# Register reads of the expert stage moved and cut in an attention and mixture-of-experts kernel

## The chip, the cores and the metric

One Trainium2 chip, of which the kernel uses one core. The metric is device time in microseconds (us) from the start to the end of one execution. The kernel before took 573.84 us as the median of three runs (573.4 to 576.78).

## What is computed

Two batches of 1024 rows of width 256 go through two layers: cross attention with 16 heads onto 77 context rows, and then a feed-forward layer with 8 experts, of which each row uses two. Cut to what matters here:

```python
x = x + xattn(layernorm(x), ctx, mask)               # 16 heads, 77 keys
u = layernorm(x)
h = u + layernorm(u) @ attn_w.T
t = layer_norm(h)                                    # 2048 rows of 256
top_vals, top_idx = top_k(t @ gate_w.T, 2)
for e in range(8):                                   # gate, up: 256 -> 1024, down: 1024 -> 256
    oe = (silu(t @ gate_proj[e].T) * (t @ up_proj[e].T)) @ down_proj[e].T
    out = out + comb[:, e:e+1] * oe                  # comb: softmax of the two chosen logits
x = x + h + out
```

All of it is in fp32. In the expert layer each fp32 operand is kept as a high part and a low part (fp32r), and a product is made of three: high by high, high by low, low by high.

## The kernel before

**Two stages.** The first (function `tiles` on every engine, up to about 205 us) takes 16 tiles of 128 rows through attention, normalisation and routing, and writes each row's number into the lists of its two experts. The second (function `experts_`, from about 206 us) takes the lists in blocks of 128 rows, all of one expert. In this input 36 blocks are computed. Which expert a block has is known only at run time, so tables of whole numbers in SBUF say it, and each engine reads an entry into a register of its own with `value_load`. In the program this is a TENSOR_LOAD followed by two rows marked ISA.

**The steps.** `pipeline` writes `experts_` out for a step number `it` = 0, 1, 2, 3, then as a hardware loop of 8 rounds with four steps written out in each (`GATHERS` = 4), and then for what is left. In a round the four steps have `it[1]` = 0, 1, 2, 3; here they are called the first, second, third and fourth step of a round. The loop's first steps are `it` = 4, 8, 12, ..., 32. In one step the engines work on different blocks: a is block `it`, b the block before it, c the one before that, d the third back.

- PE (TensorE): gate and up products of the first half of b (`gate_up(0, ...)`, lines 1346 to 1348, 12 matmuls of 512 columns); eight transposes of c's activations (line 1395); gate and up of b's second half; two transposes of a's gathered rows (line 1365); then the down product of c (24 matmuls of 256 columns, the same three lines with `aT_hi` and `aT_lo`). Ahead of the first half it waits for `tb_lo` of b (`tbl_done`) and for b's weights (`w_ready`); ahead of the down product's first and second half for `aT_lo` (`aTl_done`).
- ACT (ScalarE): silu of b's first half (line 814), `aT_hi` of c twice (line 819), silu of b's second half (line 823), the scaled rows of a (`rows_T`, line 805), then `due_parts`.
- DVE (VectorE): the weighted sum of d (line 1149), `aT_lo` of c twice (line 1157), `act` of b twice (line 1164: up product by silu), `tb_hi` and `tb_lo` of a (`rows_T`, lines 1135 and 1137), then `due_parts`. PE's next step waits for that `tb_lo`.
- POOL gathers rows, and adds the results into the output. SP loads the raw weights of each expert (3 MB, in `LOADS` = 4 pieces of 768 KB) into one of three slots, and then adds one to `raw_ready`.

**Splits.** The raw weights of experts 1 to 7 are split into a high part (ACT, line 798) and a low part (DVE, line 849), six chunks of 128x1024 each. `due_parts` looks up in `due_tab` whether step `it` has to begin a split (three chunks, `EARLY`) and whether step `it - 1` had one to begin, whose last three chunks (`LATE`) then follow. Where an entry is set it reads the expert and the slot from two more tables. An ACT split waits on `raw_ready`, and each DVE chunk on ACT's chunk (`hi_done`). So with nothing due an engine reads two values at the end of its step, with a late part three or four, with an early part four.

```python
for back_, parts in ((1, LATE), (0, EARLY)):
    with eng.If(eng.value_load(due_tab[0:1, bass.ds(n - back_, 1)], min_val=0, max_val=1)):
        expert = eng.value_load(due_expert_tab[...], ...)
        slot = eng.value_load(due_slot_tab[...], ...)
        split(slot, expert, parts)
```

**PE's reads.** PE reads two values at the start of a step (`wait_tab`: how many split chunks have to be done; `parity_tab`: the slot, through `slot_at`), the slot again ahead of b's second half, and the slot of c ahead of the down product: four in a step.

The order of the work is the order in which the code is written, for each engine by itself; there is no scheduler. The program's functions that the change touches follow, with the line numbers of the profile.

Of the kernel before, what the change touches and what calls it, by code (L numbers as in the profile page):

```python
# [161 lines left out]
def xattn_moe(nc, x, ctx, mask, wqT, wkT, wvT, woT, awT, gwT, columns, bv, bo, slot_rows, experts, out):  # L162
    with ExitStack() as stack:
# [102 lines left out]
        due_tab = sb("due_tab", [1, J], I32)  # L266
# [160 lines left out]
        def due_parts(eng, it, split):  # L427

            n = number(it)
            for back_, parts in ((1, LATE), (0, EARLY)):  # L430
                if isinstance(n, int) and not 1 <= n - back_ < BLOCKS:
                    continue
                with eng.If(eng.value_load(due_tab[0:1, bass.ds(n - back_, 1)], min_val=0, max_val=1)):
                    expert = eng.value_load(due_expert_tab[0:1, bass.ds(n - back_, 1)], min_val=1, max_val=EXPERTS - 1)
                    slot = eng.value_load(due_slot_tab[0:1, bass.ds(n - back_, 1)], min_val=0, max_val=SLOTS - 1)
                    split(slot, expert, parts)
# [8 lines left out]
        def _(sp):  # L445
# [49 lines left out]
            for e in range(1, EXPERTS):  # L495
# [10 lines left out]
                sp.sem_inc(raw_ready, 1)  # L506
# [211 lines left out]
        def _(act_e):  # L718
# [88 lines left out]

            def experts_(it, only=None):
                a, b, c = back(it, 0), back(it, 1), back(it, 2)
                has = member(only)  # L810
                if has(b):
# [16 lines left out]
                if number_is(it, 2):  # L828
                    act_e.wait_ge(due_done, 1)
                if has(c):  # L830
                    due_parts(act_e, it, split)
# [6 lines left out]
        def _(dve):  # L838
# [276 lines left out]
            def due_tables():  # L1115
# [7 lines left out]
                with nc.allow_low_precision(reason="one of seven is not 0: a whole number under 8"):  # L1123
                    step(nc.vector.tensor_reduce(due_tab[:, :], due_at[:, :, 0:EXPERTS - 1], AX_X, ALU.add),
                         nc.vector.tensor_reduce(due_expert_tab[:, :], due_of[:, :, 0:EXPERTS - 1], AX_X, ALU.add))
# [12 lines left out]

            def experts_(it, only=None):
                a, b, c, d = (back(it, lag) for lag in range(4))  # L1140
                has = member(only)

# [16 lines left out]
                if has(b):  # L1159
                    for half in range(2):  # L1160
# [11 lines left out]
                if number_is(it, 2):  # L1172
                    due_tables()
                if has(c):
                    due_parts(dve, it, split)
# [6 lines left out]
        def _(pe):  # L1182
# [190 lines left out]

            def experts_(it, only=None):
                a, b, c = back(it, 0), back(it, 1), back(it, 2)
                has = member(only)
                if has(b):
                    if number_is(b, SOON):
                        pe.wait_ge(tab_done, 1)
                    if isinstance(number(b), int) and number(b) < SOON:  # L1380
                        ready = PARTS
                    else:
                        ready = pe.value_load(wait_tab[0:1, bass.ds(number(b), 1)], min_val=1, max_val=PARTS * EXPERTS)
# [3 lines left out]
                    gate_up(0, b, parity)  # L1387
# [9 lines left out]
                if has(b):  # L1397
                    parity = slot_at(b)
                    gate_up(1, b, parity)
                if has(a) and not number_is(it, 1):  # L1400
                    rows_T(a)
                if number_is(it, 0):
# [3 lines left out]
                    rows_T(back(it, -1))  # L1406
                if has(c):
                    parity_c = slot_at(c)
                    wait_count(pe, y_done, n)
                    for i in range(IC):  # L1410
                        if i % 4 == 0:
                            pe.wait_ge(aTl_done, 2 * n + i // 4 + 1)
                        last = three_products(bank[7][:, 0:D], aT_hi[:, i, :], aT_lo[:, i, :], parity_c,
# [48 lines left out]
```

## Time and profile before

| what | value |
|---|---|
| runs | 573.4, 573.84, 576.78 us; median 573.84 |
| profiled execution, first to last instruction | 573.3 us |
| PE busy, share of the span | 521.5 us, 91% |
| DVE busy | 346.5 us, 60% |
| ACT busy | 260.8 us, 46% |
| POOL busy | 249.5 us, 44% |
| granted TensorE clock, 220 us to the end | 0.99 of full speed (2.4 GHz) |
| DMA traffic | 48.08 MB, mean 84 GB/s |

Of the profiled execution the profiler gives the span of its instructions, 573.3 us, and no device time of its own; the nearest of the three timed runs is 573.4 us, so little lies around the span, and the median is 0.5 us above it. Times of single instructions below count from the span's start. Register, branch and semaphore instructions have no rows of their own: they show only as idle time of the engine ahead of the next row, with "issue" as its cause where the profile sees nothing that was waited for.

### The profile page before, as it was taken

The page shows a single profiled execution, that of the slowest core. Times are in us where ns is not written, and L with a number is a line of the kernel's source. Part 1 is how long each engine was busy: PE and PEld are TensorE (multiplying, and loading weights), DVE is VectorE, ACT ScalarE, POOL GpSimd, SP SyncE. Part 2 cuts the span into 40 slices and gives each one's busy share as a digit, 9 for nine tenths or more (in the row PEclk, how much of TensorE's full clock was granted, in tenths as well). Part 3 has the DMA queues.
Part 4 walks back from the last instruction along what each step waited for, and adds up shares of the span by engine and source line. Part 5 has one row for each costly group of instructions (what it writes and reads, how often), then busy time and mean ns, then how long its engine had stood idle before and what let it go on. Part 6 is the DMA issues. An engine that isn't in the chain of part 4 may idle for free.

```text
span 573.3 us, 13958 instructions
## 1 busy us (share of the span) xinstructions
PE 521.5 (91%) x3389; PEld 448.9 (78%) x3390; DVE 346.5 (60%) x810; ACT 260.8 (46%) x524; POOL 249.5 (44%) x426
## 2 busy tenths in 40 slices
PE   3789999999988459999998999999999999999993
PEld 3577888888877248888887888888888888878883
DVE  3778887888877746434387365438334366376541
ACT  1524756575654332333384254346232363365430
POOL 3032355546456774554334535444543434532222
PEclk9969998999887659999999999999999999999998
DMA  8350010101001066611101564450162101540000
GB/s 271 86 220 21 19 38 19 37 19 37 20 20 38 27 162 188 205 57 49 37 28 37 190 197 156 126 183 28 49 206 85 46 28 37 155 142 28 13 25 27
DMA packets 21369, 48.08 MB, mean 84 GB/s; under 512 B 8320, under 2 KB 13058, under 8 KB 21203
## 3 DMA queue, kind: packets, MB, share of 16 engines
q1 hardware_dynamic: 13107, 33.55, 18.2%
q0 software_dynamic: 7360, 13.19, 7.7%
q10 hardware_dynamic: 864, 0.91, 0.6%
q8 instruction: 14, 0.23, 0.2%
q14 instruction: 24, 0.20, 0.1%
HBM read 39.30 MB, written 9.39 MB: 85 GB/s over the span
## 4 chain that ended last, share of the span: by engine, by line
PE 77%; DVE 8%; issue 6%; ACT 3%; POOL 3%; DMA 1%; POOLq 0%; DVEq 0%; SPq 0%; ACTq 0%
PE psum L1346 18%; PE psum L1347 17%; PE psum L1348 17%; PE psum L1395 5%; PE psum L1216 5%; PE psum L1232 4%; PE psum L1297 2%; PE psum L1211 2%; PE psum L1256 2%; DVE s_max L873 2%; PE psum L1250 1%; PE psum L1365 1%; ACT tT L774 1%; DVE s_sb L879 1%; DMA x_sb<-in_x 1%
## 5 line engine op out<-in xcount | busy, mean ns | idle before, releaser
L1346 PE MATMUL psum<-split_w,tb_hi 128*128 x288 | 117.8, 409 | 6.3 <-issue 5.8
L1348 PE MATMUL psum<-split_w,tb_lo 128*128 x288 | 113.6, 395 | 0.0
L1347 PE MATMUL psum<-split_w,tb_hi 128*128 x288 | 113.6, 394 | 0.0
L1346 PE MATMUL psum<-split_w,aT_hi 128*128 x288 | 84.2, 292 | 3.1 <-DVE aT_lo L1157 3.0
L693 POOL DMA_INDIRECT out_x<-o_sb,add_at x36 | 36.6, 1016 | 110.1 <-DVE o_sb L1149 107.4
L1347 PE MATMUL psum<-split_w,aT_hi 128*128 x288 | 81.4, 283 | 0.0
L1348 PE MATMUL psum<-split_w,aT_lo 128*128 x288 | 81.2, 282 | 0.0
L1157 DVE TENSOR_TENSOR aT_lo<-psum,aT_hi 128x512 fp32r<-128x512 f32 x72 | 46.3, 685 | 57.2 <-ACT aT_hi L819 57.2
L849 DVE TENSOR_TENSOR split_w<-split_w (+1 forms) x48 | 56.0, 1220 | 31.9 <-ACT split_w L798 31.9
L1346 PEld LDWEIGHTS psum<-split_w,tb_hi 128*128 128x128 f32 x288 | 54.9, 191 | 18.1 <-issue 8.4
L1348 PEld LDWEIGHTS psum<-split_w,tb_lo 128*128 128x128 f32 x288 | 54.7, 190 | 11.6
L1347 PEld LDWEIGHTS psum<-split_w,tb_hi 128*128 128x128 f32 x288 | 54.9, 191 | 9.0
L1164 DVE TENSOR_TENSOR act<-psum,silu 128x512 f32<-128x512 f32 x72 | 48.7, 686 | 20.5 <-issue 18.7
L814 ACT ACTIVATE silu<-psum 128x512 f32<-128x512 f32 x36 | 21.4, 595 | 84.0 <-PE psum L1348 78.3
L1346 PEld LDWEIGHTS psum<-split_w,aT_hi 128*128 128x128 f32 x288 | 54.7, 190 | 4.3 <-issue 4.0
L649 POOL DMA_INDIRECT rows<-z_rows,gather_at x36 | 43.3, 1203 | 33.3 <-POOL gather_at L688 28.7
L656 POOL DMA_INDIRECT so_far<-out_x,add_at x36 | 37.7, 1047 | 43.8 <-POOL add_at L702 22.7
L1347 PEld LDWEIGHTS psum<-split_w,aT_hi 128*128 128x128 f32 x288 | 54.9, 191 | 0.1
L1348 PEld LDWEIGHTS psum<-split_w,aT_lo 128*128 128x128 f32 x288 | 54.9, 191 | 0.0
L819 ACT ACTIVATE aT_hi<-psum 128x512 fp32r<-128x512 f32 x72 | 39.0, 594 | 34.8 <-PE psum L1395 34.8
L798 ACT ACTIVATE split_w<-split_w x42 | 41.3, 1048 | 22.9 <-issue 21.4
L805 ACT ACTIVATE xnT<-psum,vecs 128x128 f32<-128x128 f32 x72 | 29.1, 453 | 38.8 <-PE psum L1365 38.8
(178 smaller groups left out, 944.4 us busy)
## 6 DMA issues: line engine op xcount, KB each, us to landing
split_w<-in_experts SPq DMA_DIRECT2D x28, 768.0 KB
split_w<-in_experts SPq DMA_DIRECT2D x1, 3072.0 KB
x_sb<-in_x SPq DMA_DIRECT2D x4, 512.0 KB, 9.6
z_rows<-rows SPq DMA_DIRECT2D x16, 128.0 KB, 1.7
out_x<-x_sb SPq DMA_DIRECT2D x16, 128.0 KB, 1.7
blk<-lists POOLq DMA_DIRECT2D x36, 1.0 KB
rows<-z_rows,gather_at POOLq DMA_INDIRECT x36, 3.2
so_far<-out_x,add_at POOLq DMA_INDIRECT x36
```

The source lines that it names most:

```text
L649: nc.gpsimd.indirect_dma_start(zg[:, place_, :], None, z2_rows, bass.IndirectOffsetOnAxis(ap=gather_at[:, place_, :], axis=0), bounds_chec ...
L656: nc.gpsimd.indirect_dma_start(so_far[:, par, :], None, out_rows, bass.IndirectOffsetOnAxis(ap=add_at[:, par, :], axis=0), bounds_check=TO ...
L693: nc.gpsimd.indirect_dma_start(out_rows, bass.IndirectOffsetOnAxis(ap=add_at[:, c.par, :], axis=0), y[:, c.par, :], None, bounds_check=TOK ...
L798: nc.scalar.activation(high(slot, part), low(slot, part).bitcast(F32), ACT.Copy).then_inc(hi_done, 1)
L805: nc.scalar.activation(tbT[:, a.par, k, :], bank[6][:, k * P:(k + 1) * P], ACT.Identity, bias=vecs[:, b2_c, k:k + 1], scale=vecs[:, g2_c, ...
L819: nc.scalar.activation(aT_hi[:, 4 * half:4 * half + 4, :], bank[4 + half], ACT.Copy).then_inc(aTh_done, 1)
L849: nc.vector.tensor_tensor(low(slot, part), low(slot, part).bitcast(F32), high(slot, part).bitcast(F32), ALU.subtract).then_inc(w_ready, 1)
L1157: nc.vector.tensor_tensor(aT_lo[:, 4 * half:4 * half + 4, :], bank[4 + half].rearrange("p (i t) -> p i t", i=4), aT_hi[:, 4 * half:4 * hal ...
L1164: nc.vector.tensor_tensor(act[:, half * 512:half * 512 + 512], bank[1 + 2 * half], silu[:, half, :], ALU.mult).then_inc(act_done, 1)
L1346: nc.tensor.matmul(dst, hi, w_hi, start=first, stop=False)
L1347: nc.tensor.matmul(dst, hi, w_lo, start=False, stop=False)
L1348: return nc.tensor.matmul(dst, lo, w_hi, start=False, stop=last)
```

## The change

Four things are changed.

1. On ACT and DVE `due_parts` no longer reads. A new function `due_values` reads the expert and the slot of step `it`'s entry (`splits_due`), and hands those of the step before over in the dictionary `held`, where that step stands in the same round. In the first step of a round there is nothing to hand over, so it reads both entries: four values; the other three steps read two. Entry 0 of `due_expert_tab` now means that nothing is due, `due_tab` is gone, and the branch is taken on the expert's register.
2. The place of the reads: on ACT between `aT_hi` of c and the second silu; on DVE between the second `act` and `rows_T`. Before, they stood behind `rows_T` on both.
3. On PE the values of the next step's block (`block_values(a)`) are read ahead of the down product's waits, in the first three steps of a round, and a block's slot is kept in a register for its second half and its down product. The first step of a round reads five values (two at its start as before, three ahead of the down product), the second and third two each, the fourth none.
4. SP adds one to `raw_ready` after each half of an expert's raw weights, and ACT's early chunks wait for the first half alone, the late ones for both.

One reduction over 43 entries goes with `due_tab`. The diff, cut:

```diff
+        def splits_due(eng, n):
+            if isinstance(n, int) and not 1 <= n < BLOCKS:
+                return None
+            return (eng.value_load(due_expert_tab[0:1, bass.ds(n, 1)], min_val=0, max_val=EXPERTS - 1),
+                    eng.value_load(due_slot_tab[0:1, bass.ds(n, 1)], min_val=0, max_val=SLOTS - 1))
+
+        def due_values(eng, it, held):
             n = number(it)
+            late = held.pop("begun") if it[1] and "begun" in held else splits_due(eng, n - 1)
+            held.clear()
+            early = held["begun"] = splits_due(eng, n)
+            return late, early
+
+        def due_parts(eng, due, split):
+            for values, parts in zip(due, (LATE, EARLY)):
+                if values is not None:
+                    with eng.If(values[0]):
+                        split(values[1], values[0], parts)
...
-                sp.sem_inc(raw_ready, 1)
+                    if (i + 1) % (LOADS // 2) == 0:
+                        sp.sem_inc(raw_ready, 1)
...
-                act_e.wait_ge(raw_ready, expert + 1)
+                act_e.wait_ge(raw_ready, expert * 2 + (1 if parts == LATE else 0))
...
                         nc.scalar.activation(aT_hi[:, 4 * half:4 * half + 4, :], bank[4 + half], ACT.Copy).then_inc(aTh_done, 1)
+                if has(c) and not number_is(it, 2):
+                    due = due_values(act_e, it, held)
                 if has(b):
...
                         nc.vector.tensor_tensor(act[:, half * 512:half * 512 + 512], bank[1 + 2 * half], silu[:, half, :], ALU.mult).then_inc(act_done, 1)
+                if has(c) and not number_is(it, 2):
+                    due = due_values(dve, it, held)
                 if has(a) and not number_is(it, 1):
                     rows_T(a)
...
+                if it[1] == 0 or only is not None:
+                    held.clear()
+                slot_c = held.get("slot")
...
-                    parity = slot_at(b)
+                    ready, slot = held.pop("next") if "next" in held else block_values(b)
+                    held["slot"] = slot
...
-                    parity = slot_at(b)
-                    gate_up(1, b, parity)
+                    gate_up(1, b, slot)
...
+                if has(c) and slot_c is None:
+                    slot_c = slot_at(c)
+                if has(a) and only is None and it[1] < it.unroll - 1:
+                    held["next"] = block_values(a)
                 if has(c):
-                    parity_c = slot_at(c)
                     wait_count(pe, y_done, n)
```

What stands in the program, in a round of the loop. First DVE, in the first step of a round, from the second `act` (line 1164 before, 1187 after) on; L1135 and L1154 are `tb_hi`. Before:

```order
L1164 TENSOR_TENSOR act<-psum,silu 128x512 [waits aT_ps,u_ps,silu_done]
L1134 ISA
L1135 CAST tb_hi<-xnT 128x256 [waits tb_done]
L1136 REGISTER_ALU
L1137 TENSOR_TENSOR tb_lo<-xnT,tb_hi 128x256 [waits tbh_done]
L433 ISA
L433 TENSOR_LOAD due_tab
L433 ISA x2
L433 COMPARE_AND_BRANCH
```

After:

```order
L1187 TENSOR_TENSOR act<-psum,silu 128x512 [waits aT_ps,u_ps,silu_done]
L430 ISA
L430 TENSOR_LOAD due_expert_tab
L430 ISA x2
L431 REGISTER_ALU
L431 TENSOR_LOAD due_slot_tab
L431 ISA x2
L430 ISA
L430 TENSOR_LOAD due_expert_tab
L430 ISA x2
L431 REGISTER_ALU
L431 TENSOR_LOAD due_slot_tab
```

The two instructions of `tb_hi` and `tb_lo`, which stood right behind `act`, now stand behind four TENSOR_LOADs: a fourth one's two ISA rows and one more ISA row follow the last one shown, and then comes the CAST of L1154 into `tb_hi`. The reads that stood behind `tb_lo` are gone from there.

Then ACT, in the second step of a round, from `aT_hi` (line 819 before, 836 after) on; L823 and L842 are the second silu. Before:

```order
L819 ACTIVATE aT_hi<-psum 128x512 [waits y_ps,aT_ps] x2
L821 REGISTER_ALU
L823 ACTIVATE silu<-psum 128x512 [waits act_done,g_ps]
L802 REGISTER_ALU
L805 ACTIVATE xnT<-psum,vecs 128x128 [waits tbl_done,tb_ps]
L805 ACTIVATE xnT<-psum,vecs 128x128
L433 TENSOR_LOAD due_tab
L433 ISA x2
L433 COMPARE_AND_BRANCH
```

After:

```order
L836 ACTIVATE aT_hi<-psum 128x512 [waits y_ps,aT_ps] x2
L430 ISA
L430 TENSOR_LOAD due_expert_tab
L430 ISA x2
L431 REGISTER_ALU
L431 TENSOR_LOAD due_slot_tab
L431 ISA x2
L840 REGISTER_ALU
L842 ACTIVATE silu<-psum 128x512 [waits act_done,g_ps]
L815 REGISTER_ALU
L818 ACTIVATE xnT<-psum,vecs 128x128 [waits tbl_done,tb_ps]
```

Two TENSOR_LOADs now stand ahead of the second silu (four in the first step of a round), and none behind `rows_T`.

Last PE, at the end of the first step of a round and the start of the second: what stands ahead of the next block's first matmul. Before:

```order
L1348 MATMUL psum<-split_w,aT_lo 128x256
L1383 ISA
L1383 TENSOR_LOAD wait_tab
L1383 ISA x2
L1372 REGISTER_ALU
L1372 TENSOR_LOAD parity_tab
L1372 ISA x2
L1386 REGISTER_ALU [waits w_ready]
L139 REGISTER_ALU [waits tbl_done]
L1346 ISA [waits silu_done]
```

After:

```order
L1374 MATMUL psum<-split_w,aT_lo 128x256
L1420 REGISTER_ALU [waits w_ready]
L139 REGISTER_ALU [waits tbl_done]
L1372 ISA [waits silu_done]
L1372 MATMUL psum<-split_w,tb_hi 128x512
```

Two TENSOR_LOADs stood between the last matmul of the down product and the waits of the next block; now the waits follow the matmul at once, and the loads stand ahead of the down product.

## Rows read from the trace of the kernel before

**Rows 1.** The page of the profile: its first line.

```profile
span 573.3 us, 13958 instructions
```

**Rows 2.** PE's waits after 200 us: us in total, times, longest.

```profile
PE psum L1346 <- issue: 5.8, 8, 1.1
...
PE psum L1346 <- DVE aT_lo L1157: 3.0, 2, 1.8
```

**Rows 3.** Chain of waits: the transposes of seven steps; start us, us, what.

```profile
229.93 0.87 PE psum L1395 x8
...
287.35 0.87 PE psum L1395 x8
...
298.06 0.87 PE psum L1395 x8
...
310.44 0.87 PE psum L1395 x8
...
320.08 0.87 PE psum L1395 x8
...
329.54 0.87 PE psum L1395 x8
...
553.57 0.87 PE psum L1395 x8
```

**Rows 4.** Timeline of ACT around a split: start, us, line, [idle <-cause].

```profile
333.40 0.81 ACT L805 ACTIVATE xnT<-psum,vecs 128x128 f32<-128x128 f32 x2 [0.98 <-PE psum L1365]
...
336.26 2.96 ACT L798 ACTIVATE split_w<-split_w  x3 [2.04 <-issue]
...
345.25 2.96 ACT L798 ACTIVATE split_w<-split_w  x3 [1.58 <-issue]
```

**Rows 5.** Timeline of DVE around the same split.

```profile
334.57 0.42 DVE L1137 TENSOR_TENSOR tb_lo<-xnT,tb_hi 128x256 fp32r<-128x256 f32 x1
...
337.86 3.50 DVE L849 TENSOR_TENSOR split_w<-split_w  x3 [2.86 <-ACT split_w L798]
...
341.67 1.28 DVE L1157 TENSOR_TENSOR aT_lo<-psum,aT_hi 128x512 fp32r<-128x512 f32 x2
...
346.94 3.50 DVE L849 TENSOR_TENSOR split_w<-split_w  x3 [2.13 <-ACT split_w L798]
```

**Rows 6.** Chain of waits after that split.

```profile
345.74 0.63 issue
```

**Rows 7.** Timeline in step 2, where the table of splits is made.

```profile
228.58 0.46 DVE L1128 TENSOR_REDUCE due_slot_tab<-due_of 1x43 int32<-1x301 f32 x1
...
231.20 0.48 DVE L1149 SCALAR_TENSOR_TENSOR o_sb<-psum,blk,so_far 128x256 f32<-128x256 f32 x1 [2.17 <-issue]
...
230.82 0.60 ACT L814 ACTIVATE silu<-psum 128x512 f32<-128x512 f32 x1 [5.67 <-issue]
```

**Rows 8.** Timeline of an ordinary first step of a round, and the next start.

```profile
320.56 1.09 ACT L819 ACTIVATE aT_hi<-psum 128x512 fp32r<-128x512 f32 x2 [1.13 <-PE psum L1395]
...
322.37 0.60 ACT L823 ACTIVATE silu<-psum 128x512 f32<-128x512 f32 x1 [0.72 <-PE psum L1348]
...
323.79 0.69 DVE L1164 TENSOR_TENSOR act<-psum,silu 128x512 f32<-128x512 f32 x1 [0.71 <-issue]
...
324.87 0.29 DVE L1135 CAST tb_hi<-xnT 128x256 fp32r<-128x256 f32 x1 [0.39 <-ACT xnT L805]
...
325.20 0.43 DVE L1137 TENSOR_TENSOR tb_lo<-xnT,tb_hi 128x256 fp32r<-128x256 f32 x1
...
326.62 0.40 PE L1346 MATMUL psum<-split_w,tb_hi 128*128 x1
...
336.07 0.40 PE L1346 MATMUL psum<-split_w,tb_hi 128*128 x1
```

**Rows 9.** Timeline at the first block: from `tb_lo` to PE.

```profile
208.93 0.43 DVE L1137 TENSOR_TENSOR tb_lo<-xnT,tb_hi 128x256 fp32r<-128x256 f32 x1
...
209.61 0.79 PE L1346 MATMUL psum<-split_w,tb_hi 128*128 x1 [0.51 <-DVE tb_lo L1137]
```

More of the change, by code:

```diff
@@ L265, in xattn_moe @@
         due_of = sb("due_of", [1, J, EXPERTS])
-        due_tab = sb("due_tab", [1, J], I32)
         due_expert_tab = sb("due_expert_tab", [1, J], I32)
@@ L806, in rows_T @@
                                          bias=vecs[:, b2_c, k:k + 1], scale=vecs[:, g2_c, k:k + 1]).then_inc(tb_done, 1)
+            held = {}
             def experts_(it, only=None):
@@ L810, in experts_ @@
                 has = member(only)
+                if only is not None:
+                    held.clear()
                 if has(b):
@@ L829, in experts_ @@
                     act_e.wait_ge(due_done, 1)
+                    due = due_values(act_e, it, held)
                 if has(c):
-                    due_parts(act_e, it, split)
+                    due_parts(act_e, due, split)
             pipeline(act_e, experts_, USUAL_BLOCKS, 2, 4, GATHERS)
@@ L1137, in rows_T @@
                 nc.vector.tensor_tensor(tb_lo[:, a.par, :, :], tbT[:, a.par, :, :], tb_hi[:, a.par, :, :].bitcast(F32), ALU.subtract).then_inc(tbl_done, 1)
+            held = {}
             def experts_(it, only=None):
@@ L1141, in experts_ @@
                 has = member(only)
+                if only is not None:
+                    held.clear()
                 def weighted():
@@ L1173, in experts_ @@
                     due_tables()
+                    due = due_values(dve, it, held)
                 if has(c):
-                    due_parts(dve, it, split)
+                    due_parts(dve, due, split)
             pipeline(dve, experts_, USUAL_BLOCKS, 3, 4, GATHERS)
@@ L1372, in slot_at, with block_values @@
                 return pe.value_load(parity_tab[0:1, bass.ds(number(b), 1)], min_val=0, max_val=SLOTS - 1)
+            def block_values(b):
+                if isinstance(number(b), int) and number(b) < SOON:
+                    return PARTS, slot_at(b)
+                return pe.value_load(wait_tab[0:1, bass.ds(number(b), 1)], min_val=1, max_val=PARTS * EXPERTS), slot_at(b)
+            held = {}
             def experts_(it, only=None):
@@ L1376, in experts_ @@
                 has = member(only)
+                if it[1] == 0 or only is not None:
+                    held.clear()
+                slot_c = held.get("slot")
                 if has(b):
@@ L1379, in experts_ @@
                         pe.wait_ge(tab_done, 1)
[L1380 to L1383, printed above, removed]
-                    parity = slot_at(b)
+                    ready, slot = held.pop("next") if "next" in held else block_values(b)
+                    held["slot"] = slot
                     pe.wait_ge(w_ready, ready)
                     pe.wait_ge(tbl_done, number(b) + 1)
-                    gate_up(0, b, parity)
+                    gate_up(0, b, slot)
                 if has(c):
@@ L1412, in experts_ @@
                             pe.wait_ge(aTl_done, 2 * n + i // 4 + 1)
-                        last = three_products(bank[7][:, 0:D], aT_hi[:, i, :], aT_lo[:, i, :], parity_c,
+                        last = three_products(bank[7][:, 0:D], aT_hi[:, i, :], aT_lo[:, i, :], slot_c,
                                               GU_COLS + i * D, D, i == 0, i == IC - 1)
```

11 lines of the change are left out of this document (1 added, 10 removed).

## The prediction, made before the changed kernel ran

> **What bounds the kernel now.** I read the page first, then PE's waits, the chain, and the timelines of ACT, DVE and PE around a step with a split and an ordinary one. The span is 573.3 us [rows 1]. The change touches only the expert stage, from 206 us on, and there PE works almost without a break: its idle time is 5.8 us in eight pieces with no cause shown, and 3.0 us in two waits for `aT_lo` [rows 2]. The chain shows where they lie. An ordinary step takes 329.54 - 320.08 = 9.46 us [rows 3]. From the transposes of step 3 to those of step 36 are 33 steps and 323.64 us; 33 x 9.46 is 312.2, so 11.5 us are lost. A step behind an early split costs 298.06 - 287.35 = 10.71, that is 1.25 too much; the one that gets a late and an early split together 310.44 - 298.06 = 12.38, or 2.9 too much; the one into a new round 320.08 - 310.44 = 9.64, or 0.2 too much. Eight new rounds are 1.5 us, the double one 2.9, and the six steps behind a single early split share the remaining 7.1, 1.2 each. These 10 us are all that the change could win; the rest is matmuls at full clock.
>
> **How a split loses 1.2 us.** ACT ends `rows_T` at 334.21 and begins the split 2.04 us later, with nothing waited for: four reads and two branches. A late part, behind three reads, has 1.58 [rows 4]. On DVE the gaps behind `tb_lo` are 2.86 and 2.13 [rows 5]; ACT's first chunk is done about 1.0 us after its start, that is at 337.25 and 346.24, so DVE's starts at 337.86 and 346.94 are set by its own reads. The chunks take 3.5 us, the next step's `aT_lo` ends at 342.95 instead of about 341.4, and PE, whose sequencer gets the second half of the down product only then and has two reads of its own behind it, is idle for 0.63 at 345.74 [rows 5, 6].
>
> **Part 1: reads away from the split.** With the values at hand ACT begins 0.3 us behind `rows_T` (two branches), at about 334.5, and has its first chunk at 335.5; DVE's 3.5 us then end near 339.2, ahead of `aT_hi`, and `aT_lo` is no longer late. I take the whole excess of the six: -7.1 (bounds -5 and -7.5). In the double step DVE has six chunks, 7.0 us, the pairs of `aT_lo` and `act` (1.28 each pair), the sum 0.48, `tb_hi` and `tb_lo` 0.76: 10.8 us, more than a step, and now two reads on top (1.0 to 1.4 by what follows). DVE's work from one `tb_lo` to the next is then about 11.9 us against 9.46, so 2.4 us of the 2.9 stay: -0.5 (bounds 0 and -1.4).
>
> **Part 2: PE's reads.** Seven of sixteen reads a round go, and none stands at the start of three steps. What that wins behind a split is in part 1. The new round may lose its 0.2: -0.5 in all (bounds 0 and -1.5). The first step of a round now has three reads ahead of the down product where it had one, but two of its waits, for `aT_lo`, end only with 341.67 + 1.28 in a split step and about 5 us into an ordinary one; PE's sequencer is free of the second half by then, so I put nothing for it.
>
> **Part 3: reads in a new place, the new cost.** Nothing in the trace shows a read between `act` and `tb_hi`, so I bound it. The price of one read on DVE: two reads with two branches and the head of the next step are 231.20 - 229.04 = 2.16 us, free of anything else [rows 7]; three reads to the chunk are 2.13, four with a branch 2.86 [rows 5]. All of 2.13 in the reads gives 0.71 each; taking the three equations together gives 0.5 with 0.25 for a branch. If the reads already begin when the instruction ahead of them is issued (0.42 earlier), they are 0.85 and 0.62. ACT: 230.82 - 229.04 = 1.78 for two with branches, 1.58 for three [rows 4, 7]: 0.25 to 0.65.
>
> What has to be met: in an ordinary first step `tb_lo` ends at 325.63, PE's next step starts at 326.62 [rows 8], and PE needs 0.24 from `tb_lo` (209.36 to 209.61) [rows 9]. So `tb_hi`, which starts at 324.87, has 0.75 us to give away: it must start by 325.62. `act` starts at 323.79 and ends at 324.48.
>
> - Second to fourth step, two reads: from 323.79 on with 0.62 to 0.85 they end at 325.0 to 325.5; from 324.48 on with 0.5 to 0.71 at 325.5 to 325.9. The stall is 0 to 0.3 us in 24 steps; PE's start at 336.07 shows a like margin, 336.07 - 334.99 = 1.08 [rows 5, 8]. I take 0.5 us in all (0 to 6.5).
> - First step of a round, four reads: from 323.79 on they end at 326.3 to 327.2, from 324.48 on at 326.5 to 327.3. Besides, ACT's four reads (1.0 to 2.6 us) begin between 321.0 and 321.65 and put off the second silu from 322.37 to as much as 323.9, and with it `act` by 0 to 0.5. `tb_hi` then starts 0.7 to 2.2 us after 325.62. In the middle of these ends, near the case of the bare reads, is 1.3 us, which PE waits with nothing queued behind it but the same block: 8 x 1.3 = +10.4 (bounds 5.6 and 17.6).
>
> **Part 4: halves of the raw weights** and the lost reduction (0.45 us of DVE in step 2). No split in the trace waits for SP: gaps ahead of ACT's chunks are alike in all, so there is nothing to win: 0. The reduction stood ahead of the idle 2.17 us [rows 7]; its 0.4 us may show once in step 3, inside the rounding.
>
> **Sum.** 573.3 - 7.1 - 0.5 - 0.5 + 0.5 + 10.4 = 576.1 us for the profiled execution. The median of the runs is 0.5 above its span, so 576.6.
>
> **A rule against this.** DVE's splits start 2.13 us behind `tb_lo` though ACT's chunk lay ready 0.7 us before [rows 5]: reads stand in line behind an instruction that waits. By the Trainium skill, Perfetto Trace Analysis, section "DVE / Act Engine Instruction", an instruction is pushed into a wait queue and the sequencer decodes the next at once. By that rule the reads would run while `act` still waits for its product, and cost nothing; rows 5 and 7 speak against it, but only for reads behind a dependent pair. And the page DMA: Bandwidth & Descriptors, "Latency and other measured facts", gives `tensor_load` a floor of about 600 ns; four would be 2.4 us by it, an estimate inside the range from the rows.
>
> **Rivals.**
>
> - *The reads hide* (the engine reads while `act` waits for PE). For it: DVE is idle for 0.71 us ahead of the second `act`, and ACT for 0.72 ahead of the second silu [rows 8]. Against it: the constant gaps of rows 5. If all of it is hidden, 573.3 - 7.1 - 1.4 - 1.0 = 563.8, with the 0.5 of the median 564.5; if half, about 570. Chance 0.2.
> - *Every step stalls* (the other side). Place: DVE between `act` and `tb_hi`, in all four steps; the reads begin only when `act` has ended and cost 0.65 to 0.7. It decides as soon as two reads end later than 325.62, that is from 0.57 each. Price: 24 x 0.2 = 4.8, and 8 x 1.8 = 14.4 with ACT's delay; 573.3 - 8.0 + 19.2 = 584.5, about 585; with reads near 0.6 about 581. For it: 0.71 is what the late split's row gives at most. Against it: with 0.5 the margin holds. Chance 0.25.
> - *The splits start no earlier* because something else held them (the raw weights, or ACT's chunk): then only the new cost is left, 573.3 + 10.9 = 584.2. Against it: the equal gaps. Chance 0.05.
>
> **Chances and range.** The forecast has 0.5, with a range of its own from 572 to 580.5. A measurement of this kernel tells about 1% (5.7 us) from no change. Faster than 568.1: most of the first rival, 0.18. Slower than 579.6: the second and the third, and the top of the forecast: 0.32. Within 1%: 0.5. The range of 8 in 10 takes in half of each rival's side: 565 to 583.
>
> **What would show it.** Right: in the first step of a round DVE's `tb_hi` starts 2 us or more behind the start of the second `act` where it was 1.08; eight PE idles of 1.0 to 1.6 us ahead of the second step of each round, caused by `tb_lo`; the step behind an early split near 9.5; the gap ahead of ACT's chunks 0.5 us or less; the double step near 11.9. Wrong: no PE idle behind `tb_lo` in first steps (the reads hide), or idles in the other steps as well (every step stalls), or a double step as long as before.

## The result, and the profile after

The changed kernel takes 581.06 us (median of 20 runs, 577.82 to 584.88), the kernel before 575.73 us in the same comparison (20 runs, 571.13 to 578.78): the ratio is 1.0104, with a 95% interval of 1.0083 to 1.0126. The change makes the kernel 1% slower. The profiled execution has a span of 580.0 us and took 581.7. A run more than 1.5% above the fastest of its kernel counts as slow: in the table below these are one of the six runs with ACT's reads behind `rows_T` and two of the six with six reads, and the medians of the other runs of these kernels are 580.96 and 593.18 us.

The profile's page of the changed kernel, its first line and two groups (columns as in the list of the costliest groups: line, engine, operation, count, busy us and mean ns, idle time before and what ended it):

```profile
span 580.0 us, 13751 instructions
...
L1372 PE MATMUL psum<-split_w,tb_hi 128*128 x288 | 118.4, 411 | 12.6 <-DVE tb_lo L1156 11.8
...
L869 DVE TENSOR_TENSOR split_w<-split_w (+1 forms) x48 | 56.0, 1221 | 1.4 <-issue 0.6
```

The 288 gate and up matmuls of this line (high by high, which stand first) had 5.8 us of idle time with no cause shown [rows 2]; they now have 12.6 us, of which 11.8 end with `tb_lo`. DVE's split chunks hardly wait any more: 1.4 us, where the profile's page of the kernel before has 31.9:

```profile
L849 DVE TENSOR_TENSOR split_w<-split_w (+1 forms) x48 | 56.0, 1220 | 31.9 <-ACT split_w L798 31.9
```

PE's waits in the same view as [rows 2]:

```profile
PE psum L1372 <- DVE tb_lo L1156: 11.8, 9, 1.5
...
PE psum L1372 <- DVE aT_lo L1180: 2.0, 2, 1.2
...
PE psum L1372 <- issue: 0.8, 1, 0.8
```

The chain, the same seven steps as in [rows 3] (step 3; steps 9 to 13; step 36):

```profile
230.23 0.88 PE psum L1429 x8
...
291.71 0.88 PE psum L1429 x8
301.19 0.88 PE psum L1429 x8
...
311.76 0.88 PE psum L1429 x8
...
321.39 0.45 PE psum L1429 x4
...
332.50 0.88 PE psum L1429 x8
...
559.61 0.46 PE psum L1429 x4
```

From step 3 to step 36 it is 559.61 - 230.23 = 329.38 us, where it was 323.64. The step behind the first early split takes 9.48 us where it took 10.71, the double one 10.57 where it took 12.38, the one into a new round 9.63 (9.64 before), and the step behind a round's first step, 321.39 to 332.50, takes 11.11 where it took 9.46. These 33 steps hold 5.7 of the 6.7 us between the two spans. Of the rest, 0.3 lie ahead of step 3 and 0.7 behind step 36 (20.4 us against 19.7, in which a gather of sums took 3.7 us instead of 2.8). All kernels below have 19.6 to 20.6 us there, whatever their reads are, so that piece is not put down to the change.

The place is DVE in the first step of a round. Its timeline there, to be held against [rows 8], and PE's next start behind it:

```profile
325.53 0.69 DVE L1187 TENSOR_TENSOR act<-psum,silu 128x512 f32<-128x512 f32 x1 [1.14 <-ACT silu L842]
328.49 0.29 DVE L1154 CAST tb_hi<-xnT 128x256 fp32r<-128x256 f32 x1 [2.27 <-issue]
328.82 0.43 DVE L1156 TENSOR_TENSOR tb_lo<-xnT,tb_hi 128x256 fp32r<-128x256 f32 x1
```

```profile
329.48 0.49 PE L1372 MATMUL psum<-split_w,tb_hi 128*128 x1 [1.37 <-DVE tb_lo L1156]
```

`tb_hi` starts 2.96 us behind the second `act`, where it was 1.08; the engine is idle for 2.27 us, `tb_lo` lands at 329.25, and PE, idle for 1.37, starts 0.23 later. The chain goes through DVE's sequencer here and so shows the reads themselves (a q behind the engine's name is its sequencer; the rows are start, us, what):

```profile
325.53 0.10 DVE act L1187
325.62 0.04 issue
325.66 0.30 DVEq L430
325.96 0.04 issue
326.00 0.19 DVEq L430
326.19 0.03 issue
326.23 0.02 DVEq L430
326.25 0.03 issue
326.28 0.04 DVEq L431
326.32 0.03 issue
326.35 0.30 DVEq L431
```

One read takes 0.70 us from start to start (325.66 to about 326.35, in three pieces), and the first begins 0.04 us behind the issue of `act`, while `act` itself runs. Four of them are 2.8 us. The 0.70 takes in the register instruction that stands between two reads (326.28, 0.04 us, and 0.03 behind it). On ACT, in the same chain, a read takes 0.61 with it.

### The profile page after: what moved, and what is told of

Read it like the earlier page. It is cut to its first block, busy times and chain, and to the rows that moved or that the text cites. A ratio compares the mean times of both kernels' runs of the same rounds, so it can differ in the third digit from the quotient of the medians.

```text
span 580.0 us, 13751 instructions
## 1 busy us (share of the span) xinstructions
PE 520.8 (90%) x3389; PEld 448.9 (77%) x3390; DVE 347.3 (60%) x809; ACT 260.3 (45%) x524; POOL 250.2 (43%) x426
## 4 chain that ended last, share of the span: by engine, by line
PE 66%; DVE 10%; issue 7%; ACT 5%; DVEq 4%; POOL 3%; ACTq 3%; DMA 2%; POOLq 0%; SPq 0%
PE psum L1372 15%; PE psum L1374 14%; PE psum L1373 14%; PE psum L1429 5%; PE psum L1258 4%; PE psum L1242 4%; PE psum L1282 2%; PE psum L1323 2%; PE psum L1237 2%; DVEq L431 2%; DVEq L430 2%; DVE s_max L893 2%; ACTq L431 2%; PE psum L1276 1%; ACT tT L786 1%
## 5 line engine op out<-in xcount | busy, mean ns | idle before, releaser
L1372 PE MATMUL psum<-split_w,tb_hi 128*128 x288 | 118.4, 411 | 12.6 <-DVE tb_lo L1156 11.8
L661 POOL DMA_INDIRECT rows<-z_rows,gather_at x36 | 40.5, 1124 | 33.3 <-POOL gather_at L700 28.7
L617 POOL DMA_INDIRECT lists<-pair,pos x32 | 38.6, 1206 | 13.5 <-issue 13.5
L1258 PE MATMUL psum<-v_chunks,pT 128*128 128x51 f32 (+2 forms) x320 | 39.4, 282 | 3.4 <-DVE v_chunks L1034 2.6
## 6 DMA issues: line engine op xcount, KB each, us to landing
split_w<-in_experts SPq DMA_DIRECT2D x1, 3072.0 KB, 10.7
```

The costliest lines, as they stand in the source:

```text
L617: nc.gpsimd.indirect_dma_start(lists, bass.IndirectOffsetOnAxis(ap=pos_of(t8)[:, k:k + 1], axis=0), pair_of(t8)[:, k, :], None, bounds_che ...
L661: nc.gpsimd.indirect_dma_start(zg[:, place_, :], None, z2_rows, bass.IndirectOffsetOnAxis(ap=gather_at[:, place_, :], axis=0), bounds_chec ...
L1258: done = nc.tensor.matmul(o_bank[:, first * VW:(first + heads) * VW], pT[0:w, t3[1], c, :], v_chunks[0:w, c, t3[1], 0:heads, :].rearrange( ...
L1372: nc.tensor.matmul(dst, hi, w_hi, start=first, stop=False)
```

## The experiments

Besides the ratio, each kernel has the time from step 3 to step 36 in the chain of its profiled execution, called the stage: 323.64 us before, 329.38 in the changed kernel. It leaves out the attention stage, in which the clock and with it the time differ from run to run. Two executions with the same work agree in it to 0.1 us (323.64 and 323.59, below). The experiments ran in three groups, each with runs of the kernel before beside them (medians 575.43, 574.88 and 577.82 us), and each ratio is to those of its own group; so two rows are compared by ratio or stage rather than by median.

| kernel | median, us | ratio to before (95%) | stage, us |
|---|---|---|---|
| changed kernel | 581.06 | 1.0104 (1.0083 to 1.0126) | 329.38 |
| DVE's reads behind `rows_T` | 571.43 | 0.9929 (0.9901 to 0.9958) | 318.68 |
| ACT's reads behind `rows_T` | 581.34 | 1.0130 (1.0093 to 1.0168) | 327.42 |
| late entry of a first step behind `rows_T` | 569.56 | 0.9909 (0.9876 to 0.9942) | 316.77 |
| reads in idle gaps | 569.53 | 0.9909 (0.9879 to 0.9939) | 317.4 |
| before, with PE's reads changed | 574.65 | 1.0003 (0.9973 to 1.0034) | 322.82 |
| before, with halves counted | 573.91 | 0.9991 (0.9961 to 1.0022) | 323.59 |
| changed, with PE's reads as before | 583.22 | 1.0150 (1.0114 to 1.0185) | 331.16 |
| six reads in a first step | 596.03 | 1.0375 (1.0324 to 1.0426) | 340.92 |
| four reads in every step | 606.54 | 1.0507 (1.0447 to 1.0567) | 352.98 |
| before, with reads in idle gaps | 570.89 | 0.9906 (0.9870 to 0.9942) | 319.3 |
| late entry behind, entry 1 not read | 566.46 | 0.9830 (0.9785 to 0.9876) | 315.48 |
| idle gaps, entry 1 not read | 568.51 | 0.9860 (0.9823 to 0.9898) | 315.91 |

(Where the chain does not show step 3's transposes, it was put 9.48 us, one step, behind step 2's.)

**DVE's reads behind `rows_T`.** The cause tried first: which engine's reads hold PE.

```diff
-                if has(c) and not number_is(it, 2):
-                    due = due_values(dve, it, held)
                 if has(a) and not number_is(it, 1):
                     rows_T(a)
...
+                if has(c) and not number_is(it, 2):
+                    due = due_values(dve, it, held)
                 if has(c):
                     due_parts(dve, due, split)
```

> The changed kernel with DVE's reads behind rows_T again, ACT's and PE's as changed. Theory (DVE's four reads ahead of tb_hi in the first step of a round cost 1.6 us each round): the eight idles of PE behind tb_lo go, 13 us of the changed kernel's time; the splits begin about 1.4 us later on DVE and give back 1 to 3 us. About 570 us, ratio to before 0.990. Rival (ACT's reads ahead of the second silu are the cause): the idles stay, about 580 us, ratio above 1.005.

Ratio 0.9929, stage 10.7 us shorter than the changed kernel's. PE's waits have no row with `tb_lo` left:

```profile
PE psum L1372 <- DVE aT_lo L1180: 3.5, 3, 2.0
PE psum L1372 <- issue: 0.8, 1, 0.8
```

The eight idles are gone, and the price is what was expected: the chunks begin later on DVE, two of the steps behind a single split take 9.89 and 10.09 us, the double one 11.77, and `aT_lo` holds PE three times for 3.5 us. The rival, that ACT's reads are the cause by themselves, falls: here they still put off `act`, to 324.02 us, but `tb_hi` starts right behind it, at 324.72 and so 5.04 us behind the transposes of its step (319.68), where 5.54 would do.

**ACT's reads behind `rows_T`.** The same move on ACT alone.

```diff
-                if has(c) and not number_is(it, 2):
-                    due = due_values(act_e, it, held)
                 if has(b):
                     act_e.wait_ge(g_ps, 2 * number(b) + 2)
...
+                if has(c) and not number_is(it, 2):
+                    due = due_values(act_e, it, held)
                 if has(c):
                     due_parts(act_e, due, split)
```

> The changed kernel with ACT's reads behind rows_T again, DVE's and PE's as changed. Theory: the second silu of a first step is no longer late, which gives back the 0.38 us by which it puts off act, 8 x 0.38 = 3 us; the rest of the stall stays: about 578 us, ratio 1.004. Rival (ACT's reads are the cause): all 13 us come back, about 568 us, ratio 0.987.

The chain of this kernel for steps 10 to 13:

```profile
298.80 0.88 PE psum L1429 x8
...
310.43 0.88 PE psum L1429 x8
...
320.11 0.88 PE psum L1429 x8
...
330.79 0.88 PE psum L1429 x8
```

The step behind a first step takes 10.68 us instead of 11.11: ACT's reads put off `act` by about the 0.4 us that were expected, 8 x 0.43 = 3.4 us. But with the chunks late on ACT the double step grows to 11.63 us, and 1.1 are lost again, so that the stage is 2.0 us shorter. No gain is measured in the time of the whole (the interval of the ratio takes in the changed kernel's 1.0104); the gain of 3 us that was expected was too large. PE's idle behind `tb_lo` is still 7.9 us in eight waits: the larger part of the stall is DVE's.

**The late entry of a first step read behind `rows_T`**, on both engines. Two reads then stand ahead of `tb_hi` in every step, as they do in the changed kernel's other three.

```diff
-            late = held.pop("begun") if it[1] and "begun" in held else splits_due(eng, n - 1)
+            late = held.pop("begun") if it[1] and "begun" in held else (lambda: splits_due(eng, n - 1))
...
             for values, parts in zip(due, (LATE, EARLY)):
+                if callable(values):
+                    values = values()
```

> The changed kernel, but in the first step of a round the late entry is read behind rows_T on ACT and DVE, so that two reads stand ahead of tb_hi in every step. Theory (two reads fit into the margin of 0.75 us, four do not): no idle of PE behind tb_lo in any step, about 568 us, ratio 0.987. Rival (every read ahead of tb_hi costs its share): half of the stall stays, about 574.5 us, ratio 0.998.

DVE in a first step of this kernel:

```profile
321.35 0.69 DVE L1189 TENSOR_TENSOR act<-psum,silu 128x512 f32<-128x512 f32 x1 [0.73 <-issue]
322.90 0.32 DVE L1156 CAST tb_hi<-xnT 128x256 fp32r<-128x256 f32 x1 [0.86 <-ACT xnT L820]
```

`tb_hi` is 1.55 us behind `act`, 0.47 later than before, and PE does not wait: all steps but those into a new round, the double one and step 3's are 9.48 us. The ratio is 0.9909, 569.56 us; 0.987 and 568 were expected, 0.998 by the rival. Half the reads take away the whole stall, not half of it.

**Reads in idle gaps.** DVE's behind the weighted sum, where it then waits for `aT_hi`; ACT's at the head of a step.

```diff
                 weighted()
+                if has(c) and not number_is(it, 2):
+                    due = due_values(dve, it, held)
...
+                if has(c) and not number_is(it, 2):
+                    due = due_values(act_e, it, held)
                 if has(b):
                     act_e.wait_ge(g_ps, 2 * number(b) + 1)
```

> The changed kernel with the reads in gaps in which the engine is idle anyway: DVE's behind the weighted sum, ahead of aT_lo (idle about 3 us), ACT's at the head of a step, ahead of the first silu (idle 3.5 us). Theory: all of the stall goes and the whole gain of the splits stays: 567 us, ratio 0.985, the steps behind a split as long as the others, 9.46 to 9.5 us, the double one near 10.6. Rival (reads cost wherever they stand, because PE's idle comes from the splits or from PE's own reads): 575 us or more, ratio 1.0.

Ratio 0.9909, and a stage 12 us shorter than the changed kernel's, with the double step at 10.47 us. The total is 2.5 us more than expected. The step from 3 to 4 takes 11.6 us here, where the changed kernel has 10.58 and the kernel before 9.91.

**Before, with PE's reads changed**, the rest as before. Of the diff it has PE's part alone, with

```diff
+                if has(a) and only is None and it[1] < it.unroll - 1:
+                    held["next"] = block_values(a)
```

> The kernel before with PE's reads alone changed. Theory: behind an early split PE loses its own two reads that stand between the down product and the next block, 0.6 us in the four places that are not a new round, and up to as much more where the first matmuls run short of queue; the three at a new round stay, and aT_lo is as late as before. About -3 us, ratio 0.995. Rival (the five reads of the first step of a round slow PE): the same or slower, ratio 1.0 or above.

No change is measured (1.0003), and the stage is 0.8 us shorter. The gap behind an early split moves rather than goes; three pieces of the chain:

```profile
315.08 0.64 issue
...
353.84 0.65 issue
...
392.66 1.03 issue
```

Behind the first split the step is 9.78 us where it was 10.71, but the gaps of 0.64 and 0.65 now lie at the next new round, and the one of 1.03 stays. PE's idles with no cause shown are 4.6 us in six instead of 5.8 in eight, and those behind `aT_lo` 3.9 us in two instead of 3.0. Where PE's own two reads are gone from the start of a step, a late `aT_lo` no longer ends in an idle; the late `aT_lo` stays, and holds PE at the next step that has the reads. The 3 us expected did not come.

**Before, with the raw weights counted by halves.**

```diff
-                act_e.wait_ge(raw_ready, expert + 1)
+                act_e.wait_ge(raw_ready, expert * 2 + (1 if parts == LATE else 0))
...
-                sp.sem_inc(raw_ready, 1)
+                    if (i + 1) % (LOADS // 2) == 0:
+                        sp.sem_inc(raw_ready, 1)
```

> The kernel before with raw_ready counted by halves alone. Theory: no split waits for the raw weights, so nothing changes, ratio 1.000 within 0.002. Rival (the early split waited for the second half): 1 to 3 us faster, ratio 0.996.

Ratio 0.9991, stage 323.59 against 323.64 us: nothing, as the theory says.

**The changed kernel with PE's reads as before**: PE's part of the diff undone, with

```diff
-                    ready, slot = held.pop("next") if "next" in held else block_values(b)
...
+                        ready = pe.value_load(wait_tab[0:1, bass.ds(number(b), 1)], min_val=1, max_val=PARTS * EXPERTS)
+                    parity = slot_at(b)
```

> The changed kernel with PE's reads as before. Theory: PE's reads are done while it waits for tb_lo or for its queue, so the stall stays and little changes: 581 to 583 us, ratio 1.010 to 1.013. Rival (PE's five reads in a first step make part of the 13 us): faster than the changed kernel by several us, ratio near 1.003.

Ratio 1.0150; the stage is 1.8 us longer than the changed kernel's, 0.9 of it in the double step (11.45 us). The idles behind `tb_lo` are 11.8 us in eight, against 11.3 (11.8 less the 0.5 at the first block). PE's part of the change is a small gain (1.8 us of the stage), and PE's five reads in a first step cost nothing that shows.

**Six reads in a first step**, on DVE alone:

```diff
                     due = due_values(dve, it, held)
+                if has(c) and has(a) and it[1] == 0 and not isinstance(it[0], int):
+                    splits_due(dve, number(it))
```

> The changed kernel with two more reads on DVE ahead of tb_hi in the first step of each of the eight rounds. Theory: each read costs PE 0.71 us there, 8 x 2 x 0.71 = 11.4 us: 592.5 us, ratio 1.030, tb_hi 4.4 us behind act. Rival (the delay is a fixed one of the place, as of a branch or a fetch of code at the new round): under 3 us more.

The stage is 11.5 us longer than the changed kernel's, and the median of its runs other than the slow ones is 593.2 us, where 592.5 was expected; the ratio, 1.0375, is above the 1.030 expected. DVE there:

```profile
324.94 0.69 DVE L1187 TENSOR_TENSOR act<-psum,silu 128x512 f32<-128x512 f32 x1 [1.14 <-ACT silu L842]
329.12 0.29 DVE L1154 CAST tb_hi<-xnT 128x256 fp32r<-128x256 f32 x1 [3.49 <-issue]
```

`tb_hi` is 4.18 us behind `act`: 2.96 + 2 x 0.61. The two added reads in the chain, which have no register instruction ahead of them:

```profile
327.78 0.30 DVEq L430
...
328.40 0.30 DVEq L431
```

The cost goes with the number of reads, and so it is no fixed price of a new round. A read costs less than the 0.71 us that were expected: in seven of the eight steps behind a first step two more reads make 1.17 to 1.28 us, 0.6 each. The eighth, from 320.80 on, takes 13.90 us where the others take 12.3 to 12.5, and without it the sum would be about 10 us, not 11.5. There the clock fell: the granted clock is 0.51 of full speed between 331.3 and 334.3 us, near the lower of the two levels (1.2 of 2.4 GHz), and 1.00 in the same place of the other seven, and a matmul of 512 columns takes 0.43 us in the chain where it has 0.23 elsewhere:

```profile
331.60 0.43 PE psum L1375
```

PE had been idle for 2.58 us ahead of it, but for 2.58 to 2.77 us in others, in which the clock stayed; what made it fall here is open.

**Four reads in every step**, by the same lines for the other steps:

```diff
+                if has(c) and has(a) and it[1] > 0 and not isinstance(it[0], int):
+                    splits_due(dve, number(it))
```

> The changed kernel with two more reads on DVE ahead of tb_hi in the second, third and fourth step of each of the eight rounds, so that four stand there in every step. Theory (sum of reads over a margin, DVE's reads begin with the issue of the second act): those steps rise from 9.48 to about 10.6 us, 24 x 1.1 = 26 us, near 607 us, ratio 1.055; but the step that works behind six split chunks stays at 10.6, since there DVE's sequencer is ahead of the engine and its reads run while chunks are computed. Rival (reads begin only when act has ended, or always cost): that step rises too, to 12 us.

606.54 us and a ratio of 1.0507, where 607 and 1.055 were expected. An ordinary later step grows from 9.48 to about 10.47 us. The rows of DVE that tell the two theories apart: an ordinary step, and the step with six chunks ahead of it.

```profile
301.63 0.69 DVE L1187 TENSOR_TENSOR act<-psum,silu 128x512 f32<-128x512 f32 x1 [0.73 <-issue]
304.39 0.29 DVE L1154 CAST tb_hi<-xnT 128x256 fp32r<-128x256 f32 x1 [2.07 <-issue]
...
313.54 1.28 DVE L1187 TENSOR_TENSOR act<-psum,silu 128x512 f32<-128x512 f32 x2
314.84 0.29 DVE L1154 CAST tb_hi<-xnT 128x256 fp32r<-128x256 f32 x1
```

In the ordinary step `tb_hi` is 2.76 us behind `act`. Behind the six chunks the same four reads stand in the program, and `tb_hi` starts 1.30 us behind the first of two back-to-back `act`s: nothing of the 2.8 us of reads is seen. That step takes 10.82 us, where the rival had 12.

**Before, with the reads in idle gaps**, PE and SP as before. Against the kernel with reads in idle gaps:

```diff
-                    ready, slot = held.pop("next") if "next" in held else block_values(b)
...
+                    parity = slot_at(b)
...
-                    if (i + 1) % (LOADS // 2) == 0:
-                        sp.sem_inc(raw_ready, 1)
+                sp.sem_inc(raw_ready, 1)
```

> The kernel before with its split reads in the idle gaps of DVE and ACT (as in the kernel of the fourth run) and nothing else: PE's reads and raw_ready as before. Theory (nearly all of the gain is the earlier start of the splits): the steps behind a single early split go from 10.4 to 10.8 down to 9.5 to 9.7, about -7 us in the stage, 1 to 2 us short of the version that has PE's reads too: 569 to 570.5 us, ratio 0.991. Rival (PE's own reads are what made PE late behind a split): the gain is half, ratio 0.996.

570.89 us, ratio 0.9906; the stage is 4.3 us shorter than before. The steps behind a single early split take 9.5 to 9.7 us, three of the steps behind those 9.8 to 9.9, and the double one 11.34. Against the version with PE's reads it misses 1.9 us of stage. The moved split reads are most of the gain.

**Entry 1 not read in step 2.** No split can be due at step 1, and the changed kernel reads that entry behind the making of the tables, where all engines wait for it.

```diff
-            if isinstance(n, int) and not 1 <= n < BLOCKS:
+            if isinstance(n, int) and not 2 <= n < BLOCKS:
```

> The kernel of the third run (late entry of a first step read behind rows_T), and in step 2 entry 1, in which nothing can be due, is not read: two reads less on ACT and DVE between the table and step 3. Theory: step 3 to 4 goes from 10.6 to about 9.9 or less; the stage is 0.7 to 1.4 us shorter, 568.5 us, ratio 0.989. Rival (that step waits for POOL's gather or the sums): no change.

> The kernel of the fourth run (reads in idle gaps), and entry 1 is not read in step 2. Theory: as in the other, steps 2 to 4 lose 0.7 to 1.4 us; 568.5 us, ratio 0.989. Rival: no change.

With the late entry behind `rows_T`: 566.46 us, ratio 0.9830 (0.9785 to 0.9876), the lowest ratio of the table; 568.5 and 0.989 were expected. The stage is 1.3 us shorter than without the edit. The step from 3 to 4, 9.91 us before and 10.5 to 10.8 in the versions above that keep the changed kernel's reads, is 9.48. All that is left of PE's waits in the stage is the double step's:

```profile
PE psum L1374 <- DVE aT_lo L1182: 2.1, 2, 1.2
```

With the reads in idle gaps the stage is 1.5 us shorter as well (315.91), at 568.51 us: the step from 3 to 4 goes from 11.6 to 10.48 us, and of two idles of PE, 0.85 and 0.80 us, one of 0.74 is left. In this kernel the reads at the head of step 3 follow those of step 2; that the idle left comes from this is not shown.

## Why the prediction was right, and where it missed

The forecast was 576.6 us, with a range of its own from 572 to 580.5 and a range of 8 in 10 from 565 to 583. Measured are 581.06 us, inside the wider range and 0.6 above the narrower. "Slower than 579.6" had a chance of 0.32 and "within 1%" one of 0.5; the ratio, 1.0104, lies at the edge between the two, as its interval takes in 1.01. The way was right, and the size was about half: +2.8 us forecast, +5.7 us in the stage. The sum, step by step, in us of the stage:

| step of the prediction | forecast | measured |
|---|---|---|
| six steps behind a single early split | -7.1 | -7.1: each is as long as its neighbours |
| double step | -0.5 | -1.8 (12.38 to 10.57) |
| new rounds, PE | -0.5 | -0.3 |
| later steps, two reads | +0.5 | +0.7 (9.46 to 9.48, 33 times) |
| first steps, four reads | +10.4 | +13.3 (8 x 1.66) |
| step 3 to 4 | 0 | +0.7 (9.91 to 10.58) |
| stage | +2.8 | +5.5 by these rows, +5.74 by the chain |

The other terms were off by 4.0 us, all to the same side (too little cost, too much gain). That the sum is no further off is in part luck: the double step gave back 1.3 us more than forecast, for a reason that the working did not have.

- *Reads away from the split*: the mechanism and the size held. ACT begins the split ahead of the end of `rows_T`, and DVE's chunks end in time for `aT_hi`. The changed kernel's rows for the split of [rows 4, 5], ACT first:

```profile
336.39 0.81 ACT L818 ACTIVATE xnT<-psum,vecs 128x128 f32<-128x128 f32 x2 [0.99 <-PE psum L1391]
337.09 2.95 ACT L811 ACTIVATE split_w<-split_w  x3
```

```profile
338.08 0.43 DVE L1156 TENSOR_TENSOR tb_lo<-xnT,tb_hi 128x256 fp32r<-128x256 f32 x1
338.63 3.50 DVE L869 TENSOR_TENSOR split_w<-split_w  x3
...
343.08 1.29 DVE L1180 TENSOR_TENSOR aT_lo<-psum,aT_hi 128x512 fp32r<-128x512 f32 x2 [0.56 <-ACT aT_hi L836]
```

  The 2.04 us ahead of ACT's split [rows 4] and the 2.86 ahead of DVE's [rows 5] are gone, and `aT_lo` waits for `aT_hi`, not for chunks.
- *Double step*: here a step of the working failed. I charged two reads of 1.0 to 1.4 us to DVE's row of work. They cost nothing there: DVE's rows in that step of the changed kernel are

```profile
304.92 1.28 DVE L1180 TENSOR_TENSOR aT_lo<-psum,aT_hi 128x512 fp32r<-128x512 f32 x2
306.11 1.28 DVE L1187 TENSOR_TENSOR act<-psum,silu 128x512 f32<-128x512 f32 x2
307.31 0.28 DVE L1154 CAST tb_hi<-xnT 128x256 fp32r<-128x256 f32 x1
307.63 0.42 DVE L1156 TENSOR_TENSOR tb_lo<-xnT,tb_hi 128x256 fp32r<-128x256 f32 x1
308.04 3.54 DVE L869 TENSOR_TENSOR split_w<-split_w  x3
```

  with `tb_hi` right behind the pair of `act`s. While chunks are computed the sequencer runs ahead, does the reads, and finds the engine still busy. A read costs only where the engine has caught up with its sequencer. The kernel with four reads everywhere shows it a second time. Of the signs named, "the double step near 11.9" is the one that did not come.
- *Four reads in a first step*: place, mechanism and bounds held; the term was too small by 2.9 us on 10.4. From the transposes of its step, `tb_hi` was allowed to start by 325.62 - 320.08 = 5.54 us and starts at 328.49 - 321.39 = 7.10: 1.56 us too late, where 0.7 to 2.2 were expected and 1.3 taken. ACT's reads put off `act` by 0.43 of it (4.14 us behind the transposes instead of 3.71), near the upper end of the bounds of 0 to 0.5; DVE's, at 0.70 each from `act`'s issue on, lie in the middle of theirs. PE's idle is 11.3 us in eight (11.8 less the 0.5 at the first block), 1.4 each, and the step is 1.66 longer. Of the rest, 0.16 is the way in which the idle is counted, from the end of the last matmul's row, 0.28 us long, while in an unbroken row the next matmul starts 0.12 behind its start; and 0.1 lies in the first matmul behind the idle (0.49 us where an ordinary one has 0.40), which was not in the sum.
- *Two reads in the other steps*: they fit, as forecast. Of the margin of 0.75 us for `tb_hi`, 0.47 is used. By that margin the rival in which every step stalls was one read away; with two more reads there a step grew by 1.0 us.
- *Step 3 to 4*: not in the forecast at all. I put the reads of step 2 at nothing; there ACT and DVE read four values instead of two right behind the tables. The last two experiments show it: without entry 1 that step is 1.1 us shorter in both.
- *Halves of the raw weights*: 0, and nothing measured.
- *The rival that the reads hide* fails in first steps and holds in the double step. By the Trainium skill, Perfetto Trace Analysis, section "DVE / Act Engine Instruction", an instruction that waits for semaphores sits in a queue while the sequencer goes on; the chain above has DVE's first read 0.04 us behind the issue of `act`, not ahead of it, so here a waiting instruction does hold the reads behind it. By the Trainium skill, DMA: Bandwidth & Descriptors, "Latency and other measured facts", `tensor_load` has a floor of about 600 ns; the trace agrees, with 0.61 us on ACT, and 0.70 on DVE or 0.61 without the register instruction between two reads.
- The base of the forecast was a median of three runs, 573.84; over twenty it is 575.73. The 576.6 would have read 578.5 on that base, and the ratio is what the explanation goes by. The 0.5 us that the sum adds to the span is too small as well: the changed kernel's profiled execution took 1.7 us more than its span. In the first rival, 563.8 + 0.5 is 564.3, not 564.5; nothing hangs on it.

What stays open is the 0.02 us by which every ordinary step grew. It shows in every kernel with the new `due_values`, wherever its reads stand, and not in the two kernels that are the one before with PE's reads or the halves alone changed. Why the time of the kernel with ACT's reads behind shows none of the 2.0 us that its stage gained is in part a matter of the clock. Over the 177 runs for which a mean granted clock is on record (0.936 to 0.964), a clock lower by 0.01 goes with 3.8 us more, an estimate by a straight line with a level of its own for each kernel. The six runs of that kernel have a median clock of 0.951, the twenty of the changed kernel 0.954. At equal clock the line puts that kernel 1.3 us below the changed one, give or take 1 us, and the kernel before 5.9 us below it, where the stage has 5.7.

## What to carry to other kernels

A read of a table into a register costs its engine 0.6 to 0.7 us of standing still, and where it stands decides whether anybody pays. Find, for each engine, the instruction on which the critical engine waits, and how much later it may start; count the reads ahead of it and compare (here two of 0.7 us fitted and four did not), the first step of an unrolled loop by itself, because nothing held in a register comes over from the round before. Reads belong behind that instruction, or into a gap in which the engine waits anyway, or behind work that keeps it busy while its sequencer runs ahead.

## What the runs showed of the hardware

- A register read is 0.70 us on DVE and 0.61 on ACT, with the register instruction between two reads; two added reads on DVE without it took 0.61 each. Reads in a row don't overlap each other: four took 2.8 us. The first begins 0.04 us behind the issue of the instruction ahead of it and runs beside it.
- Behind back-to-back work the reads are free: with four reads in the program `tb_hi` started 1.30 us behind the start of a pair of `act`s that takes 1.28, against 2.76 for one `act` and four reads in an ordinary step.
- An idle of PE of 2.6 to 2.8 us ahead of a block left the granted clock at 1.00 in seven of eight places; in one it fell to 0.51 for about 3 us, and the step took 1.5 us longer.
